# Router logits out of the attention's own products, and a new order of the attention step (linear attention and a mixture of experts, one Trainium2 core)

## The chip, the core and the metric

The kernel runs on 1 core of one Trainium2 chip. The metric is the device time of one execution in microseconds (us). A time is the median of several runs; a profile is one execution more, with a span (first to last instruction) and a time of its own.

## What is computed

One layer over T = 4096 tokens of width C = 256, all in float32:

```
qkv = x @ Wqkv + bqkv;  q, k, v = split(qkv)
kq, kk = square(gamma * (y - mean) / (std + 1e-6) + beta)     # for y = q and k
out = causal linear attention of kq, kk, v in 16 heads of 16, divided by its denominators
x1 = layernorm(x + out @ Wo + bo)
logits = x1 @ router_w.T + routing_bias;  probs = sigmoid(logits)      # 8 experts, the best 2
y = shared FFN(x1) + sum of the two experts' FFN(x1), by normalised probs     # silu(g) * u, then down
result = layernorm(x1 + y)
```

The products of x and of the FFNs are split by hand in a high and a low part (fp32r operands, three products for one). The router's logits are wanted in full float32, as they pick the experts.

## The kernel before

The tokens are 32 tiles of 128 rows (`tiles`), the width is two halves of 128. A first stage handles attention, one tile a step; a second one handles the FFNs: 26 tiles of the shared FFN (`own_step`), 71 tiles of routed slots (`routed_step`), and the last 6 tiles of the shared FFN. In between POOL (GpSimd) scatters each x1 row to the slots of its two experts (52 indirect DMAs, `send`).

There is no scheduler. Each engine has its own queue, executed in order, and the order is written by hand: `step(near)` exists once for each engine. In step n, `near(0)` (`now`) is tile n, `after` is n + 1, `second` is n + 2, `third` is n + 3, `last` is n - 1 and `before_last` is n - 2; the work of several tiles overlaps in a step. Engines meet by semaphores alone. In one step:

- TensorE (PE), line 783: `score(now)`; `values(after)` (x times the values' weights); `turn_x1(before_last)` (x1 transposed); `turn_inverses(last)`; `qk(second)`; `project(last)` (times Wo); `turn_qk(after)`; `attend(now)`, `denominators(now)`, `sums(now)`; `logit(before_last)` (x1T times the router). The next step's `score` follows.
- VectorE (DVE), line 1369: `denominator`, two `add_state`, `den_inverses` of `last`; `logit_out(third_last)`; `mask(now, 0)`; `attn_out(last)`; `mask(now, 1)`; `qk_stats(second)`; `residual(last)`; `qk_moments(second)`; `x1_stats(last)`; `key_sums(after, 0)`; `x1_moments(last)`; `key_sums(after, 1)`; `qk_inverses(second)`; `x1_inverse(last)`; `qk_shift(second)`; `x1_shift(last)`.
- ScalarE (ACT), line 1039: `spread_inverses(last)`; `put_bias(second)`; `numerators(last)`; `copy_v(after)`; `copy_x1T(before_last)`; `split_x_hi(third)`; `features(after)` (four squares into `kerT`); `qk_std(second)`; `x1_std(last)`; `key_rows(after)`; `normalise(second)`; `make_x1(last)`.
- POOL, line 530: `affine_keys(after)` (two instructions); `residual_input(now)` (x plus bias, `xb_sb`); `low_x(third)`; `pair_queries(after)` (two); `products(after)`. In steps 12, 14 and 24 `split_shared_lo` is added.

Four orders matter here. PSUM bank 5 holds both the transposed inverses that `attn_out(last)` reads and the destination of `turn_qk(after)`, so `turn_qk` waits for `attn_out` (`wait(pe, attn_done, i - 1)`), as `project` does for its input. `put_bias(second)` writes the bank that `qk(second)` adds onto, and needs `normalise` of the tile ahead to be done with it. `attend` needs both masks. `x1_inverse` and `x1_shift` are a reciprocal of 128x1 and

```
dve.scalar_tensor_tensor(out=ln_shift[:, :], in0=ln_moments[:, 0:1], scalar=-1.0, in1=ln_inv[:, :],
                         op0=ALU.mult, op1=ALU.mult)
```

Behind the last step the queues go on by hand with the rest of tile 31, the first three FFN tiles and the routing (a chain of small DVE instructions by `link`, each waiting for the one ahead), whose end, `position_done`, lets POOL start the scatter. The first routed tile can be read when the scatter has landed.

## Time and profile before

| what | value |
|---|---|
| time, median of 3 runs | 845.28 us (844.32 to 846.28) |
| the profiled execution's own time | 839.14 us |
| its span | 837.4 us |
| mean granted TensorE clock | 0.986 |
| PE busy | 789.2 us (94%) |
| DVE busy | 603.1 us (72%) |
| ACT busy | 469.5 us (56%) |
| POOL busy | 403.9 us (48%) |

Busy time is the time in which an engine executes something, whether or not anyone waits for it; matmuls are pipelined, so their durations overlap. What an instruction costs in a full queue is the distance from its start to the next one's start. PEld is TensorE's weight load, which runs ahead of the matmul. The attention stage ends at about 294 us of the span, the scatter runs from 334 to 428 us, and the routed FFNs follow.

### The profile page before, as it was taken

What the parts mean: (1) busy time and instruction counts of PE and PEld (TensorE: products, weight loads), DVE (VectorE), ACT (ScalarE), POOL (GpSimd) and SP (SyncE); (2) the same over time, 40 slices, a digit from 0 to 9 for tenths busy, and PEclk for the clock granted to TensorE, in tenths of its full rate; (3) what the DMA queues carried; (4) which work ended last, traced back from release to release, by engine and by line L of the source; (5) the groups of instructions that cost most, each with busy time, mean ns of one, the idle gap of its engine ahead of it and who ended that gap; (6) DMA issues with size and microseconds to landing.
All of it is one profiled execution on the core that took longest, in us unless ns stands there. A gap on an engine that the chain in (4) does not pass through costs nothing.

```text
span 837.4 us, 21594 instructions
## 1 busy us (share of the span) xinstructions
PE 789.2 (94%) x6680; PEld 655.4 (78%) x6680; DVE 603.1 (72%) x1511; ACT 469.5 (56%) x1015; POOL 403.9 (48%) x551
## 2 busy tenths in 40 slices
PE   6999999999999979999989999999999999999981
PEld 4677777777777758888878888888888888888870
DVE  6788888888888847666556776767666766776565
ACT  5576676666666552555435555555555555555534
POOL 6455556655565300788733444444444444444305
PEclk9999999999999998999999999999999999999996
DMA  4544412113110120676533333333333333333365
GB/s 126 215 191 156 133 52 65 52 52 90 52 39 21 59 76 26 197 216 210 178 116 76 52 51 56 60 51 51 59 56 52 52 51 62 54 51 52 66 211 202
DMA packets 54739, 77.22 MB, mean 92 GB/s; under 512 B 6784, under 2 KB 47616, under 8 KB 53504
## 3 DMA queue, kind: packets, MB, share of 16 engines
q1 hardware_dynamic: 35168, 45.35, 16.8%
q0 software_dynamic: 13296, 17.87, 12.5%
q10 hardware_dynamic: 6192, 12.85, 5.3%
q8 instruction: 58, 0.95, 0.5%
q14 instruction: 25, 0.20, 0.1%
HBM read 39.39 MB, written 36.66 MB: 91 GB/s over the span
## 4 chain that ended last, share of the span: by engine, by line
PE 46%; POOL 10%; DVE 5%; issue 5%; DMA 3%; ACT 3%; ACTq 0%; SPq 0%; POOLq 0%; DVEq 0%
PE psum L776 22%; PE psum L880 13%; POOL slot_rows L569 9%; PE psum L861 4%; DMA in_sb<-slot_rows 3%; PE psum L761 2%; PE psum L640 1%; PE psum L735 1%; DVE f_stats L1663 1%; POOL sum_rows L606 1%; ACT hT_hi L1135 1%; PE psum L694 1%; DMA own_sb<-sum_rows 1%; DVE h_sb L1367 0%; PE psum L677 0%
## 5 line engine op out<-in xcount | busy, mean ns | idle before, releaser
L1569 DVE TENSOR_TENSOR down_lo<-down_sb,down_hi 128x1024 fp32r<-128x1024 f32 x71 | 87.0, 1226 | 85.7 <-ACT down_hi L1146 85.7
L880 PE MATMUL psum<-down_hi,hT_hi 128*128 128x256 f32 x412 | 125.5, 305 | 6.6 <-DVE hT_lo L1360 6.6
L606 POOL DMA_INDIRECT sum_rows<-y_sb,back_index x71 | 111.7, 1574 | 23.2 <-issue 23.2
L1146 ACT ACTIVATE down_hi<-down_sb 128x1024 fp32r x71 | 75.2, 1059 | 75.6 <-PE psum L880 75.6
L880 PE MATMUL psum<-down_hi,hT_lo 128*128 128x256 f32 x412 | 115.5, 280 | 0.0
L880 PE MATMUL psum<-down_lo,hT_hi 128*128 128x256 f32 x412 | 115.4, 280 | 0.0
L562 POOL TENSOR_TENSOR turn<-ones 128x1 f32<-128x1 f32 x71 | 23.0, 325 | 178.5 <-ACT y_sb L1156 164.6
L1016 ACT ACTIVATE in_hi<-psum 128x256 fp32r<-128x256 f32 x103 | 39.6, 384 | 104.8 <-PE psum L761 104.8
L1367 DVE TENSOR_TENSOR h_sb<-psum,h_sb 128x512 f32<-128x512 f32 x103 | 71.1, 691 | 27.5 <-PE psum L776 14.5
L776 PE MATMUL psum<-up_all,in_hi 128*128 x284 | 87.9, 391 | 0.0
L1360 DVE TENSOR_TENSOR hT_lo<-psum,hT_hi 128x512 fp32r<-128x512 f32 x103 | 70.7, 686 | 22.2 <-ACT hT_hi L1135 22.2
L880 PEld LDWEIGHTS psum<-down_hi,hT_hi 128*128 128x128 f32 x412 | 78.0, 189 | 8.9 <-DVE hT_lo L1360 7.1
L1275 DVE TENSOR_TENSOR scores<-psum,causal 128x1024 f32<-128x1024 f32 x64 | 78.1, 1221 | 8.6 <-PE psum L677 7.0
L1135 ACT ACTIVATE hT_hi<-psum 128x512 fp32r<-128x512 f32 x103 | 60.4, 586 | 36.7 <-PE psum L861 36.7
L880 PEld LDWEIGHTS psum<-down_lo,hT_hi 128*128 128x128 f32 x412 | 78.4, 190 | 0.1
L880 PEld LDWEIGHTS psum<-down_hi,hT_lo 128*128 128x128 f32 x412 | 78.1, 190 | 0.0
L1023 ACT ACTIVATE h_sb<-psum 128x512 f32<-128x512 f32 x103 | 61.8, 600 | 26.4 <-PE psum L776 21.0
L569 POOL DMA_INDIRECT slot_rows<-x_all,position_i x52 | 61.7, 1186 | 16.1 <-issue 15.2
L966 ACT ACTIVATE kerT<-psum,gb_sb 128x128 f32<-128x128 f32 x128 | 48.2, 456 | 37.8 <-PE psum L664 37.8
L500 POOL TENSOR_TENSOR q_pair<-kerT,head_of_pair 128x256 f32<-128x256 f32 x64 | 42.1, 678 | 55.2 <-ACT kerT L966 55.2
L861 PE MATMUL psum<-ident,h_sb 128*128 128x128 f32 x412 | 62.6, 275 | 3.7 <-DVE h_sb L1367 3.6
L776 PEld LDWEIGHTS psum<-up_all,in_hi 128*128 128x128 f32 x284 | 53.3, 188 | 11.6
(200 smaller groups left out, 2077.7 us busy)
## 6 DMA issues: line engine op xcount, KB each, us to landing
slot_rows<-zero_rows SPq DMA_DIRECT2D x8, 1174.5 KB, 5.4
in_sb<-slot_rows SPq DMA_DIRECT2D x71, 130.5 KB, 2.6
xT_sb<-xT SPq DMA_DIRECT2D x32, 128.0 KB, 3.6
x_sb<-x SPq DMA_DIRECT2D x32, 128.0 KB, 2.0
down_sb<-ffn_w SPq DMA_DIRECT2D x8, 512.0 KB, 3.9
gate_raw<-ffn_w ACTq DMA_DIRECT2D x8, 512.0 KB, 4.4
up_raw<-ffn_w ACTq DMA_DIRECT2D x8, 512.0 KB, 4.4
own_sb<-sum_rows SPq DMA_DIRECT2D x16, 256.0 KB, 6.1
```

What stands on the lines that cost most here:

```text
L569: pool.indirect_dma_start(out=slot_rows, in_=x1_row(Tile(0, n)), in_offset=None, out_offset=bass.IndirectOffsetOnAxis(ap=position_i[:, k, ...
L606: pool.indirect_dma_start(out=sum_rows, in_=y_sb[:, b, :], in_offset=None, out_offset=bass.IndirectOffsetOnAxis(ap=back_index[:, m % 4:m % ...
L776: mm = pe.matmul(dst, x_part[:, b, a, :], w[:, words], start=a == 0 and n == 0, stop=a == halves - 1 and n == 2)
L861: mm = pe.transpose(hT_ps[:, m, :], h_sb[:, m * P:(m + 1) * P], ident[:, :])
L880: mm = pe.matmul(y_ps(i, t.parity == 0), h_part[:, m, :], w[:, m * C:(m + 1) * C], start=m == 0 and n == 0, stop=m == inner - 1 and n == l ...
L1023: act.activation(h_sb[:, :], src, ACT.Silu).then_inc(silu_done, 1)
L1135: act.activation(hT_hi[:, :, :], hT_ps, ACT.Copy).then_inc(hT_done, 1)
L1146: act.activation(down_hi[:, :], words_of_expert, ACT.Copy).then_inc(part_hi_done, 1)
L1275: dve.tensor_tensor(scores[:, b, n * hpg:(n + 1) * hpg, :], score_ps[:, n * 2:n * 2 + 2, :].rearrange("p j (h t) -> p (j h) t", t=P), caus ...
L1360: dve.tensor_tensor(hT_lo[:, :, :], hT_ps, hT_hi[:, :, :].bitcast(F32), ALU.subtract).then_inc(hT_lo_done, 1)
L1367: dve.tensor_tensor(h_sb[:, :], src, h_sb[:, :], ALU.mult).then_inc(h_done, 1)
L1569: dve.tensor_tensor(down_lo[:, :], words_of_expert, down_hi[:, :].bitcast(F32), ALU.subtract).then_inc(part_lo_done, 1)
```

## The change

The logits are linear in the sum res = x + attention @ Wo + bo, since x1 = res * inv + shift for each row: logits = inv * (res @ R) + shift * (column sums of R) + bias, with R the transposed router weights. Now res @ R comes as 8 more columns of `res`: the router's columns are appended to the values' weights (x @ R, twice, to fill 16 columns), and Wo @ R and bo @ R, computed once at the start by 6 transposes and 8 small products, are appended to Wo and bo. `turn_x1`, `copy_x1T`, `logit` and `logit_out` go. A scaled copy on ACT (`make_logits`) and a second addition on POOL come in each step, three DVE instructions once behind the last step. `wo_ps` and `v_ps` now share columns of bank 7. The orders of DVE, ACT and PE in a step change, and so does the order behind the last step. The diff, cut to its core:

```diff
-        wo_ps, v_ps = bank[7][:, 0:C], bank[7][:, C:2 * C]
+        router_ps = bank[6][:, 0:4 * E].rearrange("p (n e) -> p n e", e=E)
+        wo_ps, v_ps = bank[7][:, 0:C + E], bank[7][:, 0:C + 2 * E]
```

POOL, `residual_input`:

```diff
-                pool.tensor_tensor(xb_sb[:, b, :], x_sb[:, b, :], bo_sb[:, :], ALU.add).then_inc(xb_done, 1)
+                pool.wait_ge(v_copied, i + 1)
+                pool.tensor_tensor(xb_sb[:, b, C:], x_logits(b), bo_sb[:, C:], ALU.add)
+                pool.tensor_tensor(xb_sb[:, b, 0:C], x_sb[:, b, :], bo_sb[:, 0:C], ALU.add).then_inc(xb_done, 1)
```

PE, `values` and the two new functions (6 transposes; 8 products with 8 columns):

```diff
-                products_of_x(v_ps, t, slice(2 * C, 3 * C)).then_inc(v_mm, 1)
+                products_of_x(v_ps, t, slice(2 * C, 3 * C + 2 * E)).then_inc(v_mm, 1)
...
+            def turn_out_rows():
+                pe.wait_ge(ker_done, 2 * halves)
+                rows = (wo_sb[:, 0, 0:C], wo_sb[:, 1, 0:C], bo_sb[:, 0:C])
...
+            def route_out_rows():
+                pe.wait_ge(router_copied, 2)
```

PE, `step`, and behind the last step:

```diff
-                if before_last:
-                    turn_x1(before_last)
+                if now.index == 0:
+                    route_out_rows()
                 if last:
                     turn_inverses(last)
...
                 if second:
                     qk(second)
+                if after:
+                    turn_qk(after)
                 if last:
                     project(last)
-                if after:
-                    turn_qk(after)
...
-                if before_last:
-                    mm = logit(before_last)
                 mm.then_inc(group_mm, 1)
...
-            turn_x1(Tile(0, tiles - 2))
+            turn_in(Tile(0, 1))
             product(Tile(0, 0), None, UP, up_ps)
             turn_inverses(last)
-            turn_in(Tile(0, 1))
+            pe.wait_ge(num_copied, tiles)
+            product(Tile(0, 1), None, GATE, second_gate_ps)
             project(last)
```

ACT, the new function; its `step`, in which `put_bias(second)` stood behind `spread_inverses`, and `key_rows`, `normalise(second)` and `make_x1(last)` at the end; and behind the last step:

```diff
+            def make_logits(t):
+                i = t.index
+                act.wait_ge(ln_inv_done, i + 1)
+                act.activation(logits[:, i, :], res[:, C:], ACT.Copy, scale=ln_inv[:, :]).then_inc(logit_done, 1)
...
                 if last:
                     spread_inverses(last)
                     numerators(last)
                 if after:
                     copy_v(after)
                 if third:
                     split_x_hi(third)
+                if second:
+                    key_rows(after)
...
+                if before_last:
+                    make_logits(before_last)
+                    make_x1(before_last)
                 if after:
+                    features(after, KEYS)
+                if second:
+                    qk_std(second)
+                if after:
+                    features(after, QUERIES)
...
+                    normalise(second)
+                if third:
+                    put_bias(third)
                 if last:
                     x1_std(last)
...
-            act.wait_ge(logit_done, tiles)
+            act.wait_ge(logits_ready, 1)
             act.activation(flat(probs), flat(logits), ACT.Sigmoid).then_inc(probs_done, 1)
+            act.activation(std[:, 0:1], eps_ln[:, :], ACT.Silu)
+            copy_h(Tile(0, 1))
             silu(Tile(0, 2))
             copy_in(Tile(0, 3))
-            copy_h(Tile(0, 1))
```

DVE, `step`, and behind the last step:

```diff
-                if third_last:
-                    logit_out(third_last)
                 mask(now, 0)
+                if before_last:
+                    x1_inverse(before_last)
+                    x1_shift(before_last)
+                mask(now, 1)
                 if last:
                     attn_out(last)
-                mask(now, 1)
                 if second:
                     qk_stats(second)
                     dve.wait_ge(stats_done, second.index * 2 + 2)
+                if after:
+                    key_sums(after, 0)
+                if second:
+                    qk_moments(second)
                 if last:
                     residual(last)
                 if second:
-                    qk_moments(second)
+                    qk_inverses(second)
+                    qk_shift(second)
                 if last:
                     x1_stats(last)
                     dve.wait_ge(ln_stats_done, last.index + 1)
                 if after:
-                    key_sums(after, 0)
+                    key_sums(after, 1)
                 if last:
                     x1_moments(last)
...
+            dve.wait_ge(ln_shift_done, tiles)
+            link(dve.tensor_tensor(shift_part, over_experts(ln_shift), over_tiles(router_sum), ALU.mult))
+            link(dve.tensor_tensor(shift_part, shift_part, over_tiles(router_bias_sb[:, :]), ALU.add))
+            dve.wait_ge(logit_done, tiles)
+            dve.tensor_tensor(logits, logits, shift_part, ALU.add).then_inc(logits_ready, 1)
+            hidden(Tile(0, 0))
...
             best_of(probs, max1)
+            first_of(onehot1)
+            low_h(Tile(0, 1))
             hidden(Tile(0, 2))
             low_in(Tile(0, 3))
-            second_choice()
+            link(dve.scalar_tensor_tensor(out=rest, in0=onehot1, scalar=-4.0, in1=probs, op0=ALU.mult, op1=ALU.add))
             sum_y(Tile(0, 0))
-            low_h(Tile(0, 1))
             best_of(rest, max2)
+            low_h(Tile(0, 2))
             sum_y(Tile(0, 1))
-            low_h(Tile(0, 2))
             members()
```

## Rows read from the trace of the kernel before

**Rows 1.** The profile's page: span, and shares of the chain that ended last.

```profile
span 837.4 us, 21594 instructions
...
PE 46%; POOL 10%; DVE 5%; issue 5%; DMA 3%; ACT 3%; ACTq 0%; SPq 0%; POOLq 0%; DVEq 0%
```

**Rows 2.** Timeline, DVE: first mask of steps 3 and 29 (start us, duration us, instruction).

```profile
45.70 1.23 DVE L1275 TENSOR_TENSOR scores<-psum,causal 128x1024 f32<-128x1024 f32 x1 [0.41 <-PE psum L677]
...
272.60 1.23 DVE L1275 TENSOR_TENSOR scores<-psum,causal 128x1024 f32<-128x1024 f32 x1 [0.41 <-PE psum L677]
```

**Rows 3.** Timeline, PE and ACT in step 16, from its score to the next one's.

```profile
158.07 0.74 PEld L677 LDWEIGHTS psum<-q_pair,kerT 32*128 32x128 f32 x16
...
160.61 0.19 PEld L640 LDWEIGHTS psum<-wqkv_hi,xT_hi 128*128 128x128 f32 x1 [0.29 <-ACT psum L952]
...
161.88 0.85 PEld L735 LDWEIGHTS psum<-wo_sb,attnT 128*128 128x128 f32 x4
...
163.61 1.51 ACT L966 ACTIVATE kerT<-psum,gb_sb 128x128 f32<-128x128 f32 x4 [1.18 <-PE psum L664]
...
166.15 0.52 PEld L748 LDWEIGHTS psum<-router_sb,x1T_sb 128*128 128x128 f32 x4
...
166.69 0.74 PEld L677 LDWEIGHTS psum<-q_pair,kerT 32*128 32x128 f32 x16
```

**Rows 4.** Timeline, DVE in the same step: masks, `attn_out`, `qk_stats`.

```profile
159.28 1.23 DVE L1275 TENSOR_TENSOR scores<-psum,causal 128x1024 f32<-128x1024 f32 x1
...
161.05 0.61 DVE L1307 SCALAR_TENSOR_TENSOR attnT<-num_sb,bv_eps,psum 128x128 f32<-128x128 f32 x2 [0.55 <-ACT num_sb L984]
...
161.58 1.22 DVE L1275 TENSOR_TENSOR scores<-psum,causal 128x1024 f32<-128x1024 f32 x1
...
162.71 0.76 DVE L1250 BATCH_NORM_STATS2 stats<-psum 128x6 f32<-128x256 f32 x2
```

**Rows 5.** Timeline, two DVE instructions of few elements beside a POOL instruction each.

```profile
166.16 0.72 POOL L527 TENSOR_TENSOR prod<-kerT,ksumT 128x256 f32<-128x256 f32 x1
...
166.45 0.44 DVE L1267 SCALAR_TENSOR_TENSOR shift<-moments,inv_std 128x2 f32<-128x2 f32 x1
...
285.71 1.26 POOL L500 TENSOR_TENSOR q_pair<-kerT,head_of_pair 128x256 f32<-128x256 f32 x2 [5.14 <-ACT kerT L966]
...
286.66 0.32 DVE L1343 SCALAR_TENSOR_TENSOR ln_shift<-ln_moments,ln_inv 128x1 f32<-128x1 f32 x1
```

**Rows 6.** Durations by line (ns min/median/max): `x1_shift`, `qk_shift`, `x1_inverse`.

```profile
L1343 DVE SCALAR_TENSOR_TENSOR ln_shift<-ln_moments,ln_inv x32: 145/146/319, 34.9 to 300.2; 128x1 f32<-128x1 f32 x32
...
L1267 DVE SCALAR_TENSOR_TENSOR shift<-moments,inv_std x32: 160/442/453, 11.5 to 278.9; 128x2 f32<-128x2 f32 x32
...
L1339 DVE RECIPROCAL ln_inv<-ln_std x32: 140/143/164, 34.6 to 300.0; 128x1 f32<-128x1 f32 x32
```

**Rows 7.** Timeline, POOL in step 16: `affine_keys` begins, `residual_input`.

```profile
159.35 0.75 POOL L491 TENSOR_TENSOR k_affine<-qkn,gk_sb 128x256 f32<-128x256 f32 x1 [1.15 <-ACT qkn L947]
...
160.86 0.74 POOL L511 TENSOR_TENSOR xb_sb<-x_sb,bo_sb 128x256 f32<-128x256 f32 x1
```

**Rows 8.** Timeline, PE in step 30, where `project` waits for `attn_out`, to the next score.

```profile
282.87 0.73 PEld L735 LDWEIGHTS psum<-wo_sb,attnT 128*128 128x128 f32 x4 [0.94 <-DVE attnT L1307]
...
287.78 0.74 PEld L677 LDWEIGHTS psum<-q_pair,kerT 32*128 32x128 f32 x16
```

**Rows 9.** Timeline, start: PE's wait ahead of `qk(2)`.

```profile
19.18 0.50 PE L640 MATMUL psum<-wqkv_hi,xT_hi 128*128 128x512 f32 x1 [1.47 <-ACT psum L952]
```

**Rows 10.** Timeline, PE: `down(1)` behind the last step, and the first routed tile.

```profile
314.53 0.29 PEld L880 LDWEIGHTS psum<-down_hi,hT_hi 128*128 128x128 f32 x1 [5.46 <-DVE hT_lo L1360]
...
432.49 0.44 PE L761 MATMUL psum<-ident,in_sb 128*128 128x128 f32 x2 [2.98 <-DMA in_sb<-slot_rows]
```

**Rows 11.** Two stretches: length, busy PE, PEld, DVE, ACT, POOL; PE clock, DMA share, GB/s.

```profile
280.00:310.00 30.00, 27.30 (x268) 20.83 (x260) 17.92 (x52) 15.03 (x34) 3.19 (x5) 1.00 0.11 37
310.00:330.00 20.00, 15.38 (x84) 13.68 (x85) 13.90 (x36) 5.59 (x11) 0.00 (x0) 0.83 0.21 73
```

More of the change, by code:

```diff
@@ L224, in post_ln_block @@
         slot_number = room(slot_tiles)
+        shift_part = picked
+        ln_shift = room(tiles)
+        router_sum = room(E)
         with ExitStack() as place:
@@ L661, in turn_qk @@
                 wait(pe, attn_done, i - 1)
-                wait(pe, x1T_done, i - 2)
+                if isinstance(i, int) and i == 1:
+                    pe.wait_ge(router_copied, 2)
                 for n in range(2 * halves):
@@ L689, in attend @@
                 wait(pe, num_copied, i)
+                if isinstance(i, int) and i == 0:
+                    pe.wait_ge(router_ready, 3)
                 for a in range(halves):
@@ L830, in _ @@
             pe.wait_ge(params_loaded, ALL_PARAMS)
+            turn_out_rows()
             step(steps_at(0, 0))
@@ L839, in _ @@
             last = Tile(0, tiles - 1)
[L840 removed]
+            turn_in(Tile(0, 1))
             product(Tile(0, 0), None, UP, up_ps)
             turn_inverses(last)
[L843 removed]
+            pe.wait_ge(num_copied, tiles)
+            product(Tile(0, 1), None, GATE, second_gate_ps)
             project(last)
[L845 to L847 removed]
+            turn_in(Tile(0, 2))
             pe.wait_ge(res_done, tiles)
             product(Tile(0, 1), None, UP, second_up_ps)
[L850 to L853 removed]
             def turn_h(t):
@@ L957, in copy_v, with features @@
                 wait(act, group_mm, i - 1)
-                act.activation(v_view(v_pair[:, b, :, :]), v_ps.rearrange("p (j r d) -> p j r d", r=2, d=D),
+                wait(act, xb_done, i - 1)
+                act.activation(v_heads(b, slice(0, HEADS + 1)), v_ps.rearrange("p (h d) -> p h d", d=D),
                                ACT.Copy).then_inc(v_copied, 1)
-            def features(t):
+            KEYS, QUERIES = range(halves, 2 * halves), range(halves)
+            def features(t, which):
                 i, b = t.index, t.parity
@@ L964, in features @@
                 wait(act, group_mm, i - 1)
-                for n in (*range(halves, 2 * halves), *range(halves)):
+                for n in which:
                     act.activation(kerT[:, b, n, :], qkT_ps[:, n * P:(n + 1) * P], ACT.Square,
@@ L1043, in step @@
                     spread_inverses(last)
-                if second:
-                    put_bias(second)
-                if last:
                     numerators(last)
@@ L1059, in step @@
                 if second:
-                    qk_std(second)
+                    normalise(second)
+                if third:
+                    put_bias(third)
                 if last:
                     x1_std(last)
-                if second:
-                    key_rows(after)
-                    normalise(second)
-                if last:
-                    make_x1(last)
                 for which in range(3):
@@ L1092, in _ @@
             qk_std(Tile(0, 1))
+            copy_out_rows()
             normalise(Tile(0, 1))
+            put_bias(Tile(0, 2))
             for n in range(FIRST):
@@ L1103, in _ @@
             numerators(last)
-            copy_x1T(Tile(0, tiles - 2))
             copy_in(Tile(0, 1))
+            make_logits(Tile(0, tiles - 2))
+            make_x1(Tile(0, tiles - 2))
+            copy_in(Tile(0, 2))
             x1_std(last)
             act.activation(std[:, 0:1], eps_ln[:, :], ACT.Silu)
+            make_logits(last)
+            silu(Tile(0, 0))
             make_x1(last)
-            silu(Tile(0, 0))
-            copy_x1T(last)
             def load_chunk(j):
@@ L1370, in step @@
                 now, after, second = near(0), near(1), near(2)
-                last, third_last = near(-1), near(-3)
+                last, before_last = near(-1), near(-2)
                 if last:
@@ L1393, in step @@
                 if after:
-                    key_sums(after, 0)
+                    key_sums(after, 1)
                 if last:
                     x1_moments(last)
-                if after:
-                    key_sums(after, 1)
-                if second:
-                    qk_inverses(second)
-                if last:
-                    x1_inverse(last)
-                if second:
-                    qk_shift(second)
-                if last:
-                    x1_shift(last)
             def weight_lo(a, words, n):
@@ L1459, in _ @@
             den_inverses(last)
-            logit_out(Tile(0, tiles - 3))
+            x1_inverse(Tile(0, tiles - 2))
+            x1_shift(Tile(0, tiles - 2))
+            dve.memset(reset_by_expert, 1.0).then_inc(route, 1)
+            low_in(Tile(0, 1))
             attn_out(last)
-            low_in(Tile(0, 1))
             residual(last)
             x1_stats(last)
-            logit_out(Tile(0, tiles - 2))
+            dve.wait_ge(ln_stats_done, tiles)
             x1_moments(last)
+            low_in(Tile(0, 2))
             x1_inverse(last)
             x1_shift(last)
-            dve.memset(reset_by_expert, 1.0).then_inc(route, 1)
             dve.wait_ge(route, 1)
@@ L1472, in _ @@
             dve.wait_ge(route, 2)
-            hidden(Tile(0, 0))
-            logit_out(last)
             chained = [2]
```

131 lines of the change are left out of this document (61 added, 70 removed).

## The prediction

> **What bounds the kernel now.** I read the page first: the profiled execution has a span of 837.4 us (839.14 of its own), and almost half of the chain that ended last is PE [rows 1]. The masks of steps 3 and 29 give the attention step: 226.90 us over 26 steps, 8.73 each [rows 2]; the mask starts between them show two steps of 8.3, three of 9.6 (those with `split_shared_lo` on POOL) and 21 near 8.63. Then one ordinary step on PE, score to score: 8.62 us, in which PE waits only 0.29, for `put_bias` on ACT [rows 3]. So PE's queue is nearly the step. DVE in the same step does mask, `attn_out`, mask, with `attn_out` ended at 161.66 and PE at `project` at 161.88: today `attn_out` is just in time [rows 3, 4]. Behind the attention PE stands 5.46 us before `down(1)`, for DVE; and the first routed tile comes 2.98 us later than PE could take it, for the scatter's DMA [rows 10]. So whatever moves the end of the routing moves the routed FFNs one for one.
>
> **The change, what it takes from PE.** Per step `logit` goes, 0.54 us (166.15 to 166.69), and `turn_x1`, two transposes, about 0.22; the 0.29 of waiting for the bias goes too, as `put_bias(third)` now runs a step ahead [rows 3]. The wider products (272 for 256 columns, 264 for 256) give back some 0.05, scaled by columns. PE's own queue would be 8.62 - 0.54 - 0.22 - 0.29 + 0.05 = 7.62.
>
> **What the new DVE order does with it.** This decides. `turn_qk(after)` still waits for `attn_out(last)`, since both use bank 5, and `attn_out` now stands behind both masks and behind `x1_inverse` and `x1_shift`. From the start of score: the first mask starts at 1.21 (158.07 to 159.28), as it waits for the products; a mask takes 1.13 to the next start (161.58 to 162.71) [rows 3, 4]; the reciprocal and `x1_shift` take 0.14 and 0.15 alone [rows 6], 0.26 with a gap of about 0.03 and the overlap at the end; another mask 1.13; `attn_out` 0.61; 0.05 to PE. That is 1.21 + 1.13 + 0.26 + 1.13 + 0.61 + 0.05 = 4.39. PE by itself would be there at 161.88 - 158.07 - 0.29 - 0.22 + 0.04 = 3.27 [rows 3]. It stands 1.1 us.
>
> From that wait to the next score the nearest case is step 30, in which PE started cold on `project` behind `attn_out`: 4.91 us [rows 8]. It holds `project`, `turn_qk`, `attend`, denominators and sums as the new order does (the first two swapped), and besides them `turn_in` (0.22) and `logit` (0.54); less these, 4.15. The step cannot be shorter than 4.39 + 4.15 = 8.54, against 8.63. So of 1.05 us taken from PE hardly 0.1 reaches the step.
>
> **x1_shift beside POOL.** It reads two SBUF operands. `qk_shift`, the same instruction on 128x2, takes 0.16 alone and 0.44 as a rule, and its end is that of POOL's `products` (166.89 and 166.88); `x1_shift` itself took 0.32 once, beside `pair_queries`, and again both end together (286.98 and 286.97); the reciprocal is never held (0.164 at most) [rows 5, 6]. Today `x1_shift` stands behind `qk_shift`, when POOL has just ended. Where will it stand? About 2.5 us after score (1.21 + 1.13 + 0.17). POOL then runs `products(after)` of the step before, two `affine_keys`, the new small addition and the large one, without a gap, as their other inputs are long there: 0.69, then 1.51 for the two [rows 7], about 0.17 for the small one (estimate: it moves 8 columns), then 0.74. `products` starts when the second `key_sums` ends. I put that at 4.1 us behind the cold start of `turn_qk`: first feature on ACT after 0.67 (estimate: four transposes and the semaphore; today it starts at 163.61, waiting for them [rows 3]), first `key_sums` 0.58 later, then moments, residual, std on ACT, `qk_inverses`, `qk_shift` held by `pair_queries`, `x1_stats` and the second `key_sums`, together about 2.9 by the new queue's order (estimates from the same step). That is 0.05 before the next score, so `products` begins near 0, `affine_keys` at 0.7, the small addition at 2.2, the large one at 2.4, ended at 3.15. `x1_shift`, due at 2.5, falls into the large one and ends with it at 3.1 to 3.2 instead of 2.65: 0.45 more. Bounds: 0.0 if it slips in ahead, 0.65 if POOL has just begun. I take 0.45, as the estimate puts the addition's start only 0.1 ahead of the request. The ordinary step is then 8.54 + 0.45 = 9.0.
>
> The Trainium skill (SBUF — State Buffer, "SBUF: two separate sides") has the pair of ports that DVE and GpSimd share as an exclusive lock, held for the whole instruction by whoever starts first, and counts DVE instructions with two SBUF inputs among its users. By that rule too `x1_shift` waits for the addition to end; a mere sharing of bandwidth would double 0.15 and leave the step at 8.7. Rows 5 agree with the lock.
>
> **The sum.** (1) Start: `turn_out_rows`, six transposes, some 0.8, delays the first score by about 0.3; `route_out_rows` is eight products of 8 columns; `logit`, two such, took 0.54, so 2.2, of which the wait of 1.47 ahead of `qk(2)` hides most [rows 3, 9]. Together +1.0; bounds 0.5 and 2.5. The three small copies, and ACT's two copies of rows, lie beside PE's work. (2) 26 steps: 26 x 9.0 = 234.0, and 1.5 for the three with POOL's long instruction (today they cost 1 us each; a part is now in the hold already), 235.5 against 226.9: +8.6. (3) Steps 29 to 31: step 29 like the others; step 30 8.8, as POOL has no keys then and `x1_shift` is free but `turn_in` is there; step 31 again waits for `attn_out` behind the second mask, where today it does not. 25.7 against 22.8 from the score of step 29 (271.39) to the last denominators (294.2): +2.9. (4) Behind them. Today ACT does the sigmoid, waits for PE, loads Silu's table again and does `silu(2)`; DVE's `hidden(2)` waits for that, and `low_h(1)` stands behind it and five more. PE restarts at 314.53 after 5.46 idle, at 1.2 GHz for a part of the 20 us whose mean clock is 0.83 [rows 10, 11]. New, counted from the end of the last denominators (294.2 today): `silu(0)` ends at 8.2, as today, since residual, statistics and table load in front of it are the same, and the logits' three DVE instructions end at 8.2 too; `hidden(0)` 8.9; `turn_h(0)` and `gate_up(2)` to 12.5; `down(0)` to 14.0; `turn_h(1)` to 14.6; then `copy_h(1)` 0.6 and `low_h(1)` 0.7. By then ACT has done the sigmoid and loaded Silu's table (14.1), and DVE the first choice, five instructions of 0.46 (15.0). So `down(1)` starts at 16.0 instead of 20.3, and what follows runs at 2.4 GHz, some 1.1 more. The routing chain, whose first choice now lies in DVE's gap, ends earlier by as much: its second choice has to wait for nothing new. -5.4; bounds -3 (a wait that I miss in this hand-made order) and -6.5 (all of the idle and the clock). (5) FFNs: nothing, both the scatter and PE's shared tiles shift by (4), so the 2.98 wait stays.
>
> +1.0 + 8.6 + 2.9 - 5.4 = +7.1, worked out on the profiled execution (839.14). The median of 3 runs is 0.7% above it; I add the same difference to it: 845.3 + 7.1 = 852.4.
>
> What is hidden: ACT's queue has room for `make_logits` and the wider `copy_v`. In the new order `make_x1` ends about 4 us after score, and `features` is due at 5.5; `spread_inverses` ends at 1.3, `turn_inverses` needs it at 2.0. Bank 7, now shared, adds no wait: `values(after)` needs the residual of two steps ago, `project` the `copy_v` done at 2.6. SP's loads of x and xT wait for `xb_done` and `x_lo_done` and shift with the steps, one transfer each. Were these covers gone, each addition would cost 0.2 to 0.4 a step.
>
> **Rivals.** A. `x1_shift` slips past POOL in each step (`key_sums` ends 0.15 later than I put it, so that the small addition is the one that runs). Step 8.54: 26 steps give 222.0 + 2.9 = 224.9, -2.0; the tail +2.4, start +1.0, behind -5.4: -4.0, 841.3. For it: the margin is 0.1 us in a chain of fifteen estimates. Against: POOL's block of 3.1 us covers 2.5 wherever it begins within 0.5, and a hold by another of its instructions is as long. It ends on the other side of no change; the sign turns at a step of 8.73 (+0.2 of hold), where -5.4 pays for the rest. B. The wait at `turn_qk` is no wait, and PE's saving arrives whole: 26 x (8.73 - 7.7) = -27, and 2 to 5 behind: about 814. Against: the semaphore and 2.3 us of masks, whose lengths do not vary. C. More is lost: a second hold (`split_shared_lo`, 2.4 us long), or PE's clock falls as it idles 1.6 us in each step; at 9.3 a step, +15: 860. Against: with 0.94 idle in step 30 the granted clock stayed at 1.00; for: with 5.46 idle it did not [rows 8, 10, 11]. D. Hold and gain cancel, 843.6 to 847.
>
> **Numbers.** The forecast (+2 to +12.7) 0.58; A 0.25; B 0.04; C 0.06; D 0.07. Range 840 to 858: it takes in A and the forecast's own 847 to 858, and leaves out B and C. Within 0.2% (1.7 us, about what these runs can tell from no change): D and a little of A, 0.11. Faster: the rest of A, and B, 0.28. Slower: 0.61.
>
> **What would show it.** Each step: `attn_out` starting 3.9 to 4.3 us behind score's first weight load; PE idle over 1 us ahead of `turn_qk`, put down to DVE `attnT`; `x1_shift` near 0.6 us long and ending with POOL's `xb_sb`; mask starts 9.0 apart. At the start PE 1 us late at `qk(2)`; behind the last step an idle of about 1 us in place of 5.46. I am wrong if the masks are under 8.7 apart or `x1_shift` takes 0.15; or if the gain behind the steps is much off 5.4.

## The result and the profile after

The changed kernel takes 853.3 us (median of 4 runs, 851.41 to 855.86) against 844.8 us for the kernel before on the same chip: a ratio of 1.0101, 95% interval 1.0065 to 1.0138. It is slower by 8.5 us; 852.4 had been predicted. The profiled execution took 851.41 us, span 849.7, against 839.14 and 837.4 [rows 1]: 1.9 us under the median of after and 5.7 us under that of before, so that the two traces differ by 12.3 us in place of 8.5.

The page of after: span, busy engines, and the shares of the chain that ended last.

```profile
span 849.7 us, 21242 instructions
...
PE 772.3 (91%) x6510; PEld 633.8 (75%) x6510; DVE 603.0 (71%) x1482; ACT 474.5 (56%) x1021; POOL 406.1 (48%) x583
...
PE 55%; POOL 17%; issue 12%; DVE 8%; DMA 4%; ACT 3%; DVEq 0%; POOLq 0%; SPq 0%; ACTq 0%
```

The first masks of steps 3 and 29, from the timeline of DVE, which answer to [rows 2]:

```profile
48.96 1.23 DVE L1308 TENSOR_TENSOR scores<-psum,causal 128x1024 f32<-128x1024 f32 x1 [0.44 <-PE psum L686]
...
282.99 1.23 DVE L1308 TENSOR_TENSOR scores<-psum,causal 128x1024 f32<-128x1024 f32 x1 [0.45 <-PE psum L686]
```

234.03 us over 26 steps, 9.00 each; 8.73 before. The three steps of 9.6 are gone: every one of the 26 takes 8.9 to 9.1.

Step 16 on PE, DVE and POOL (start, duration, instruction, idle before it), for [rows 3, 4, 7]:

```profile
164.73 1.15 PE L686 MATMUL psum<-q_pair,kerT 32*128 32x256 f32 x16
...
168.04 0.40 PE L648 MATMUL psum<-wqkv_hi,xT_lo 128*128 128x512 f32 x1
169.66 0.63 PE L673 MATMUL psum<-ident,qkn 128*128 128x128 f32 x4 [1.23 <-DVE attnT L1340]
170.13 1.06 PE L746 MATMUL psum<-wo_sb,attnT 128*128 128x264 f32 x4
...
165.94 1.22 DVE L1308 TENSOR_TENSOR scores<-psum,causal 128x1024 f32<-128x1024 f32 x1 [0.31 <-PE psum L686]
167.08 0.15 DVE L1373 RECIPROCAL ln_inv<-ln_std 128x1 f32<-128x1 f32 x1
167.38 0.49 DVE L1377 SCALAR_TENSOR_TENSOR routing<-ln_moments,ln_inv 128x1 f32 x1 [0.16 <-DVE ln_inv L1373]
167.79 1.21 DVE L1308 TENSOR_TENSOR scores<-psum,causal 128x1024 f32<-128x1024 f32 x1
168.93 0.59 DVE L1340 SCALAR_TENSOR_TENSOR attnT<-num_sb,bv_eps,psum 128x128 f32<-128x128 f32 x2
...
167.12 0.74 POOL L519 TENSOR_TENSOR xb_sb<-x_sb,bo_sb 128x256 f32<-128x256 f32 x1
```

Read it from the bottom: POOL's large addition ends at 167.86, `x1_shift` (L1377, one column) at 167.87, so that the second mask starts at 167.79 (starts and ends overlap by some 0.1), `attn_out` at 168.93, 4.20 us behind score, and PE, done with `qk` at 168.44, stands 1.23 before `turn_qk` (L673). The next score starts at 173.77, 4.11 behind `turn_qk`.

Behind the last step, PE: `turn_h(0)`, `down(1)` and the first routed tile, for [rows 10]; then busy times and clock of four stretches (PE clock third from the right), for [rows 11]:

```profile
316.63 0.66 PE L874 MATMUL psum<-ident,h_sb 128*128 128x128 f32 x4 [2.33 <-DVE h_sb L1396]
...
324.92 0.39 PE L893 MATMUL psum<-down_hi,hT_hi 128*128 128x256 f32 x1 [1.26 <-DVE hT_lo L1389]
...
443.84 0.69 PE L781 MATMUL psum<-ident,in_sb 128*128 128x128 f32 x2 [5.25 <-DMA in_sb<-slot_rows]
```

```profile
303.00:313.00 10.00, 8.51 (x80) 6.08 (x81) 4.69 (x16) 2.32 (x7) 0.00 (x0) 1.00 0.17 55
313.00:319.00 6.00, 3.67 (x16) 2.73 (x15) 3.88 (x12) 4.60 (x9) 0.00 (x0) 0.91 0.12 44
319.00:325.00 6.00, 4.74 (x26) 3.92 (x24) 3.18 (x8) 3.98 (x7) 0.00 (x0) 0.81 0.10 10
325.00:331.00 6.00, 5.58 (x32) 4.67 (x33) 5.52 (x13) 1.20 (x2) 0.00 (x0) 1.00 0.54 208
```

The 5.46 of idle ahead of `down(1)` are 1.26, but PE now also stands 2.33 ahead of `turn_h(0)`, and its clock still falls afterwards: the mean is 0.91, then 0.81.

**Where the 12.3 us between the two traces arise.** To the first mask of step 3: 48.96 - 45.70 = +3.3, of which 0.9 is the start of the very first mask (18.76 and 17.83). 26 steps: +7.1. From the score of step 29 to the start of the last denominators: 25.2 against 22.4, +2.8. From there to the ranks' first product (330.18, and 321.06 before): 23.2 in place of 27.3, -4.1. From the first indirect DMA to the first routed tile: 100.2 against 98.1, +2.2. The rest +1.0. The 2.2 and the 0.9 go with the execution and not with the kernel, as the traces of the other versions below show.

### The profile page after: what moved, and what is told of

It is laid out like the page before. It is cut to its first block, busy times and chain, and to the rows that moved or that the text cites. A ratio compares the mean times of both kernels' runs of the same rounds, so it can differ in the third digit from the quotient of the medians.

```text
span 849.7 us, 21242 instructions
## 1 busy us (share of the span) xinstructions
PE 772.3 (91%) x6510; PEld 633.8 (75%) x6510; DVE 603.0 (71%) x1482; ACT 474.5 (56%) x1021; POOL 406.1 (48%) x583
## 4 chain that ended last, share of the span: by engine, by line
PE 55%; POOL 17%; issue 12%; DVE 8%; DMA 4%; ACT 3%; DVEq 0%; POOLq 0%; SPq 0%; ACTq 0%
PE psum L796 21%; PE psum L893 12%; POOL slot_rows L577 9%; PE psum L874 4%; PE psum L648 3%; PE psum L705 2%; DMA in_sb<-slot_rows 2%; PE psum L686 2%; PE psum L781 2%; PE psum L746 2%; DVE scores L1308 2%; PE psum L710 1%; PE psum L673 1%; POOL q_pair L506 1%; DVE attnT L1340 1%
## 5 line engine op out<-in xcount | busy, mean ns | idle before, releaser
L506 POOL TENSOR_TENSOR q_pair<-kerT,head_of_pair 128x256 f32<-128x256 f32 x64 | 37.9, 613 | 103.4 <-ACT kerT L982 103.4
L982 ACT ACTIVATE kerT<-psum,gb_sb 128x128 f32<-128x128 f32 x128 | 50.9, 449 | 45.7 <-PE psum L673 45.7
L577 POOL DMA_INDIRECT slot_rows<-x_all,position_i x52 | 62.8, 1209 | 16.1 <-issue 15.2
L796 PE MATMUL psum<-gate_hi,in_hi 128*128 x142 | 62.0, 437 | 0.0
```

What stands on the lines that cost most here:

```text
L577: pool.indirect_dma_start(out=slot_rows, in_=x1_row(Tile(0, n)), in_offset=None, out_offset=bass.IndirectOffsetOnAxis(ap=position_i[:, k, ...
L796: mm = pe.matmul(dst, x_part[:, b, a, :], w[:, words], start=a == 0 and n == 0, stop=a == halves - 1 and n == 2)
```

## The experiments

Twelve kernels, each compared with the kernel before on its chip. In all of them "step" is the distance of first masks, counted from step 3 to step 29.

**1. `attn_out` early.** From after:

```diff
                 mask(now, 0)
+                if last:
+                    attn_out(last)
                 if before_last:
                     x1_inverse(before_last)
                     x1_shift(before_last)
                 mask(now, 1)
-                if last:
-                    attn_out(last)
```

> The kernel after, with attn_out of the last tile put back directly behind the first mask on DVE, then x1_inverse and x1_shift, then the second mask. Nothing is left out. If the place of attn_out is what costs the step, attn_out ends 3.1 us behind the start of score and PE, which is at turn_qk 3.55 us behind it (168.04 + 0.24 - 164.73 in the trace of after), no longer waits for it; PE's queue by itself is then 3.55 + 4.11 = 7.66 us a step, and DVE's queue, 7.8 us from first mask to the last moments with a wait of 0.63 in it, is about as long. I expect steps of 7.8 us (7.6 to 8.1) in place of 9.00, no row of a wait for attnT ahead of turn_qk, and a total 29 x 1.2 = 35 us under that of after: 819 us (812 to 828). x1_shift is then asked for about 3.1 us behind score, where POOL has ended the large addition of residual_input and begun low_x, and should be held by low_x instead, 0.5 to 0.8 long. The rival, that something else (POOL's block, a bank, ACT's order) sets the 9.0 us, gives steps of 8.7 or more, over 842 us.

Measured: 828.6 us (ratio 0.9795, 0.9750 to 0.9841). Step 8.28: the ordinary ones alternate between 7.85 and 8.2, those around the shared weights' splits take 8.6 to 9.6. PE's waits for `attnT` at `turn_qk`, 34.3 us in 30 steps of after, are gone but for one of 0.8. The place of `attn_out` is the cost. The size was missed by 9 us: DVE's queue has no gap left in the ordinary steps, and the splits come up as the next bound. `x1_shift` was 0.49 to 0.56 long there, beside `low_x` as expected.

**2. POOL's addition behind `low_x`.** From after, in POOL's step:

```diff
-                if near(-1):
-                    residual_input(now)
                 if third:
                     low_x(third)
+                if near(-1):
+                    residual_input(now)
```

> The kernel after, with POOL's two additions of residual_input placed behind low_x in its step. low_x waits for ACT's xT_hi, which ends 2.84 us behind score (167.16 + 0.41 - 164.73), so POOL should stand idle from the end of affine_keys (2.27) to then, and x1_shift, asked for at about 2.5 to 2.65, finds it idle. Nothing is left out. If x1_shift is long because POOL's addition holds it, it is now 0.15 long in place of 0.49, the second mask starts about 0.35 earlier, the step is 8.65 us (8.55 to 8.75) and the total 29 x 0.35 = 10 us less than after: 843 us (840 to 846). The rival, that x1_shift takes this long by itself or by its wait for the reciprocal, gives no change: 9.0 us a step, 853 us.

Measured: 848.75 us (1.0044, 1.0021 to 1.0068), step 8.83, 8.82 in the ordinary ones. DVE and POOL in one step:

```profile
166.11 0.15 DVE L1373 RECIPROCAL ln_inv<-ln_std 128x1 f32<-128x1 f32 x1
166.42 0.16 DVE L1377 SCALAR_TENSOR_TENSOR routing<-ln_moments,ln_inv 128x1 f32 x1 [0.16 <-DVE ln_inv L1373]
166.60 1.22 DVE L1308 TENSOR_TENSOR scores<-psum,causal 128x1024 f32<-128x1024 f32 x1
...
166.68 0.74 POOL L490 TENSOR_TENSOR xT_lo<-xT_sb,xT_hi 128x256 fp32r<-128x256 f32 x1 [0.64 <-ACT xT_hi L1062]
```

The hold is real: with POOL idle the same instruction takes 0.16. But it is worth 0.18 a step and not the 0.35 expected, and 8.82 is what is left without it, more than the 8.73 of before.

**3. The x1 pair last.** From after: DVE's order first mask, `attn_out`, second mask, x1 pair; on ACT `features(after, KEYS)` ahead of `make_logits` and `make_x1`.

> The kernel after, with DVE's order first mask, attn_out, second mask, x1_inverse, x1_shift; and on ACT the two KEYS features ahead of make_logits and make_x1, so that they need not wait for the later x1_shift. Nothing is left out. x1_shift is asked for some 4.3 us behind score, when POOL has ended its block (3.83) and not begun pair_queries, so it should take 0.15 and hold nothing. Theory: PE does not wait for attn_out, steps 7.7 us (7.6 to 8.0), total 817 us (811 to 826). If it is shorter than the kernel with the pair ahead of the second mask by 0.1 to 0.5 us a step, the hold still counted there; if both are alike, PE's own queue (7.66) or DVE's is the bound of both. The rival as there: 8.7 a step or more, over 842 us.

Measured: 822.5 us (0.9724, 0.9675 to 0.9773). Step 8.06; ordinary 7.7 and 7.9; `x1_shift` 0.16 long. 6 us less than run 1, 0.22 a step. Two orders differ between the two runs (the x1 pair on DVE, the KEYS features on ACT), so the 0.22 is not the price of the hold alone.

**4. The kernel before with `attn_out` behind both masks.**

```diff
                 mask(now, 0)
-                if last:
-                    attn_out(last)
                 mask(now, 1)
+                if last:
+                    attn_out(last)
```

> The kernel before with one line moved: attn_out behind both masks instead of between them. Nothing is left out. attn_out then ends about 4.1 us behind score (1.21 + 1.13 + 1.13 + 0.6) in place of 3.6, and PE, at project 3.8 us behind it today with 4.8 us to go from there, gets it at 4.2. Theory: a step of 8.95 us (8.85 to 9.15) in place of 8.73, PE idle 0.3 to 0.5 ahead of project, put to DVE attnT; 29 x 0.25 = 7 us more, 852 us (848 to 858): the new place of attn_out alone costs about what the whole change costs in the steps. The rival, that attn_out has room there, gives 845 us and no wait.

Measured: 851.4 us (1.0054, 1.0029 to 1.0079), step 8.83 (8.95 expected), with the wait where it was expected:

```profile
166.07 1.13 PE L735 MATMUL psum<-wo_sb,attnT 128*128 128x256 f32 x4 [0.27 <-DVE attnT L1307]
```

The steps explain 2.7 us of the 6.4; 2.6 more are in the start of that execution (first mask of step 3 at 48.33 for 45.70), which run 12 speaks of. What matters: `attn_out` behind the second mask makes PE wait in before too. The step is then DVE's way to the end of `attn_out` plus what PE has left behind it. Here that is 4.13 us from score to `project` and 4.69 from there to the next score; in run 2 it is 4.72 to `turn_qk`, as the x1 pair stands in the way, and 4.11 behind it, as `logit` is gone. That both add up to 8.82 or 8.83 is chance.

**5. No routing rows at the start.** From after, without `turn_out_rows`, `route_out_rows`, `copy_out_rows`, `routes_of_out`, so that the logits lack the part of the attention's output:

```diff
-            turn_out_rows()
             step(steps_at(0, 0))
...
+            dve.memset(wo_sb[:, :, C:], 0.0).then_inc(router_ready, 1)
```

> The kernel after without the preparation at the start: turn_out_rows and route_out_rows on PE, copy_out_rows and routes_of_out on ACT are left out, and the router columns of Wo and of its bias, and router_sum, are set to zero by three small memsets on DVE, so that the logits lack the part that comes from the attention's output. The steps are as in after. By the traces, the first mask of step 3 starts 3.26 us later in after than in before; the prediction gave the start 1.0 us. If the preparation is what that costs, the mask of step 3 starts near 46 us in place of 48.96, and the total is 3 us less than after: 850 us (849 to 851.5). If most of it is something else (the new order of the steps on ACT and DVE in steps 0 to 2, the first load of xT), it gives 1 us or less: 852.5 us.

Measured: 851.7 us (1.0076, 1.0053 to 1.0098), an interval that overlaps that of after: the total doesn't settle it. In the trace step 0 is 8.34 long in place of 9.38, 1.04 less. In the other traces that have the preparation (runs 1 to 3 and 7 to 11) step 0 takes 8.78 to 9.20, so it costs 0.4 to 1.0 there. Step 1 is then 12.57 in place of 11.88: the load of xT that it needs was issued 0.7 us earlier (31.63 and 32.32) and landed no earlier (ACT goes on at 34.48 and 34.31), and step 3 begins at 48.73, 0.2 earlier.

**6. The new order behind the last step alone, on before.**

```diff
             act.activation(flat(probs), flat(logits), ACT.Sigmoid).then_inc(probs_done, 1)
+            act.activation(std[:, 0:1], eps_ln[:, :], ACT.Silu)
+            copy_h(Tile(0, 1))
             silu(Tile(0, 2))
...
             best_of(probs, max1)
+            first_of(onehot1)
+            low_h(Tile(0, 1))
             hidden(Tile(0, 2))
```

> The kernel before with the new order behind the last step alone: ACT loads Silu's table again right behind the sigmoid and does copy_h(1) ahead of silu(2); DVE makes the first choice and low_h(1) ahead of hidden(2), and low_h(2) ahead of sum_y(1). Nothing is left out. The prediction gave this part of the change 5.4 us less; between the traces of before and after it is 4.1 us, counted from the end of the last denominators to the end of the members. Alone on before I expect PE's wait ahead of down(1) to fall from 5.46 to 1 to 2 us and 4 us less in all: 841 us (839.5 to 842). If the gain needs the attention's new order too (logits made by ACT, no logit of the last tile on PE), it is 2 us or less: 843 us.

Measured: 841.3 us (0.9946, 0.9926 to 0.9966), 3.9 less by the medians and 4.6 by the ratio. PE, and the clock:

```profile
312.42 0.38 PE L880 MATMUL psum<-down_hi,hT_hi 128*128 128x256 f32 x1 [1.26 <-DVE hT_lo L1361]
317.68 0.70 PE L901 MATMUL psum<-routing 128*128 128x256 f32 x2 [0.42 <-DVE routing L1590]
```

```profile
310.00:316.00 6.00, 4.74 (x35) 4.19 (x34) 5.22 (x13) 2.27 (x6) 0.00 (x0) 1.00 0.60 193
```

The ranks start 22.1 us behind the start of the last denominators (295.59), against 27.3 before and 23.2 in after: 5.2 us earlier. Here `down(1)` starts 16.8 behind the same point, no idle between the last step and the ranks is over 1.5, and the clock stays at 1.00. In after it starts at 18.0, with a clock of 0.91 and 0.81 on the way. Run 9, whose order behind the last step is that of after, shows what this clock costs: PE waits as long for `turn_h(0)`, but the clock stays at 1.00, `down(1)` starts at 16.4 and the ranks at 21.7 (last denominators at 273.01):

```profile
282.68 0.66 PE L878 MATMUL psum<-ident,h_sb 128*128 128x128 f32 x4 [2.33 <-DVE h_sb L1404]
...
289.44 0.38 PE L897 MATMUL psum<-down_hi,hT_hi 128*128 128x256 f32 x1 [1.26 <-DVE hT_lo L1397]
...
294.71 0.70 PE L918 MATMUL psum<-routing 128*128 128x256 f32 x2 [0.44 <-DVE routing L1623]
```

```profile
279.00:285.00 6.00, 3.67 (x18) 2.75 (x17) 3.88 (x12) 4.55 (x9) 0.00 (x0) 1.00 0.13 46
285.00:291.00 6.00, 4.74 (x36) 4.30 (x35) 4.68 (x11) 4.03 (x7) 0.00 (x0) 1.00 0.29 77
```

Runs 1 and 8 are like run 9 (2.33, 1.00, 21.7); runs 2, 3, 5, 7, 10 and 11 are like after (2.33, then a granted clock of 0.50 from 12 to 14 us behind the last denominators, ranks at 23.2 to 23.3).

**7. `qk_shift` behind `x1_stats`.** From run 3, on DVE:

```diff
                     qk_inverses(second)
-                    qk_shift(second)
                 if last:
                     x1_stats(last)
+                if second:
+                    qk_shift(second)
```

> The kernel of the run with x1_inverse and x1_shift last (822.5 us), with qk_shift placed behind x1_stats on DVE instead of ahead of it. Nothing is left out. In that run DVE has no gap left in a step of 7.8 to 7.9 us, and qk_shift takes 0.62 in each, asked for in the moment in which POOL's first q_pair starts and ended with it. Behind x1_stats (0.40) it is asked for 0.2 us before that q_pair ends: it should last some 0.3, begin 0.4 later, end at the same time, and DVE gains 0.35 to 0.4 a step. Theory of the lock and of DVE as the bound: the ordinary step is then PE's, 7.66 to 7.75, and the total 29 x 0.15 to 0.2 = 4 to 6 us less: 817.5 us (815 to 820). If POOL's second q_pair gets ahead of it instead, it ends 0.6 later and the step is 0.2 or more longer: 828 us. If DVE is not the bound, nothing changes.

Measured: 822.5 us (0.9705, 0.9658 to 0.9752), as run 3. DVE and POOL:

```profile
167.88 0.42 DVE L1364 BATCH_NORM_STATS2 ln_stats<-res 128x6 f32<-128x256 f32 x1
168.22 0.40 DVE L1300 SCALAR_TENSOR_TENSOR shift<-moments,inv_std 128x2 f32<-128x2 f32 x1
168.54 0.91 DVE L1319 TENSOR_TENSOR_SCAN ksumT<-ones,ksumT,kerT 128x128 f32<-128x128 f32 x1
...
167.99 1.18 POOL L506 TENSOR_TENSOR q_pair<-kerT,head_of_pair 128x256 f32<-128x256 f32 x2 [2.37 <-ACT kerT L982]
```

4 to 6 us less had been expected. `qk_shift` is held 0.2 shorter, as meant, but the scan of `key_sums`, 0.48 long alone and also fed with two SBUF operands, now falls into the second `q_pair` and is held to 0.91. `x1_stats`, with one operand, runs beside `q_pair` unhindered. The hold moved on; what the expectation missed is that the next instruction in the queue falls beside POOL in its turn.

**8. The shared weights' splits moved, whole.** From run 7: `split_shared_lo` on POOL ahead of `pair_queries`, `split_shared_hi` on ACT ahead of the KEYS features.

> The kernel of the run before this one, with split_shared_lo on POOL placed behind low_x, ahead of pair_queries, in its three steps, and split_shared_hi on ACT ahead of the KEYS features instead of at the end of the step. Nothing is left out. In the run with the x1 pair last, the two steps at each of the three places are 8.6 and 9.1 to 9.4 long where the others are 7.8: 6.6 us in all, PE waiting 0.8 for inv_rows behind shared_hi and 0.9 for the features, which wait for key_rows and affine_keys behind the 2.4 us of shared_lo. In POOL's own gap (2.3 us between low_x and q_pair) and ACT's (0.85 ahead of KEYS) they should cost 0.2 each: 5 us less than the run before this one, 812.5 us (810 to 816). If the gaps are not there, no difference.

Measured: 831.3 us (0.9820, 0.9781 to 0.9858), 9 more than run 7, where 812.5 had been expected. DVE and POOL in step 12:

```profile
124.27 2.23 DVE L1377 SCALAR_TENSOR_TENSOR routing<-ln_moments,ln_inv 128x1 f32 x1 [0.16 <-DVE ln_inv L1373]
...
124.13 2.36 POOL L524 TENSOR_TENSOR shared_lo<-shared_raw,shared_hi 128x1024 fp32r<-128x1024 f32 x1
```

An instruction on one column is held for 2.1 us, until 126.50, when POOL's ends (126.49). Step 12 takes 10.5, and step 23 13.2, as ACT waits for the weights of `down` ahead of features that others need.

**9. The same in pieces.** From run 3: twelve pieces of 256 columns on POOL, six of 512 on ACT, one a step, in those places; the weights of `down` from step 25.

> The kernel of the run with the x1 pair last (822.5 us), with the splits of the shared weights cut up: on POOL twelve pieces of 256 columns, one a step behind low_x (steps 12 to 19 and 27 to 30), in place of three of 1024 at the end of a step; on ACT six pieces of 512 columns ahead of the KEYS features in place of three of 1024 at the end of a step. Nothing is left out. The kernel with whole splits in these places came out 9 us slower than without the move: its trace shows x1_shift held 2.23 us, to the end of shared_lo, and ACT waiting for the weights of down ahead of the features. A piece of 256 columns should take 0.74 on POOL, as low_x does, start as x1_shift ends and be over before the scan of key_sums; a piece on ACT 0.57 in a gap of 0.85. If the hold by one long instruction and the missing gap were the cause, these pieces cost 0.1 each or less and 5 us of the 6.6 come back: 817.5 us (815 to 820). If POOL's work has no room in a step of 7.8 us in any form, 822.5 or more.

Measured: 817.9 us (0.9694, 0.9653 to 0.9735), as expected. Step 7.89; the steps with a piece of POOL's take 8.1 every second time, as `x1_shift` is held 0.73 by it.

**10. Pieces, and xT earlier.** SP's order in the first steps:

```diff
+            load_xT(Tile(0, 3))
             for n in range(ZERO_FILLS):
-                load_xT(Tile(0, n + 3))
+                if n + 1 < ZERO_FILLS:
+                    load_xT(Tile(0, n + 4))
                 load_x(Tile(0, n + 2))
```

> The kernel of the run before this one, with SP's load of xT for tile n + 4 issued ahead of load_x(n + 2) and the fill of slot_rows in the first steps, not behind them. Nothing is left out. In every profiled execution so far ACT waits 4.7 to 5.9 us for xT in step 1, as SP holds it back behind load_x, which waits for xb_done of step 0, and behind a fill of 1174 KB. Without that wait steps 1 and 2 should be near 9 and 8 us in place of 11.9 and 9.5: 3.5 us less than the run before this one, 814 us (811 to 817).

Measured: 813.7 us (0.9629, 0.9592 to 0.9665), as expected: 3.7% under the kernel before, the best of the versions. Steps 1 and 2 take 7.63 and 8.13 in place of 12.0 and 9.6.

**11 and 12. That order of loads alone, on after and on before.**

> The kernel after with the same earlier load of xT and nothing else. Nothing is left out. The first mask of step 3 should start at 18.8 + 9.4 + 9.0 + 9.0 = 46.2 us in place of 48.96, and the total be 2.8 us less: 850.5 us (849 to 852). Together with the next run it tells what of the 3.3 us between the starts of before and after is a matter of when a load landed.

> The kernel before with the same earlier load of xT and nothing else. Nothing is left out. Before, the first mask of step 3 started at 45.7, 47.6 and 48.3 us in three profiled executions of the same start, from 17.8, 18.6 and 18.5 for that of step 0, so about 2 us of spread come from the load. Without the wait for xT the steps 0 to 2 should be 8.3 us each: step 3 at 17.8 to 18.6 + 24.9 = 43 to 43.5 and the total 2 to 3 us less, 842.5 us (840.5 to 844). The difference to after, counted from the first mask of step 0, is then 27.4 - 24.9 = 2.5 us, of which 1.04 is the preparation of the routing rows (9.38 - 8.34 for step 0, with and without it) and 1.4 the two longer steps; if it is 1.0, the longer steps do not count at the start.

Measured: on after 849.1 us (1.0049, 1.0023 to 1.0075), the mask of step 3 at 43.46; on before 845.7 (1.0005, 0.9981 to 1.0029), no gain where 2 to 3 us had been expected. There the 2.5 us won in step 1 (7.55 for 10.09) were lost in step 2, 14.19 long for 9.49: ACT's queue stood while it issued the load of the shared weights (start, duration):

```profile
33.52 4.30 ACTq L1099 DMA_DIRECT2D shared_raw<-ffn_w  x1
...
37.92 0.41 ACT L997 ACTIVATE inv_rows<-inv_den 128x256 f32<-128x256 f32 x1 [2.97 <-issue]
...
38.39 0.69 PE L728 MATMUL psum<-ident,inv_rows 128*128 128x128 f32 x2 [2.78 <-ACT inv_rows L997]
```

PE then ran at a granted clock of 0.50 from 38 to 44 us. Steps 0 and 1, in which neither run waits for xT, take 17.10 together on after and 15.85 on before, 1.25 less. What the whole start would cost either kernel without any of these waits is still open.

## Why the prediction was right, and where its sizes were off

**The mechanism.** PE has less to do and waits for `attn_out` instead: shown by the rows of step 16 and, from both sides, by runs 1 and 4. Of the two numbers that made the step of 9.0, both were off and cancelled. The floor without a hold was put at 8.54; run 2 gives 8.82. The term that failed is the x1 pair, "0.26 with a gap of about 0.03": from the start of the reciprocal to that of the second mask it takes 0.49 (166.11 to 166.60), since `x1_shift` waits 0.16 for the reciprocal's semaphore; and from the end of `attn_out` to PE it is 0.14, not 0.05. The way behind it, put at 4.15, is 4.11. The hold was put at +0.45 and counts 0.18 (9.00 - 8.82), as the request comes 0.26 behind the addition's start (167.38 and 167.12). So the rival in which `x1_shift` slips past POOL would not have made a faster kernel: its price of 841.3 rested on the step of 8.54, and 848.75 was measured. Two sums of the prediction are off without changing its forecast: by its own terms PE would be at `turn_qk` at 3.34 and not 3.27 (3.71 in the trace), and the chances of its rivals give 0.25 for faster and 0.64 for slower, not 0.28 and 0.61.

The Trainium skill (SBUF — State Buffer, "SBUF: two separate sides") describes the port pair of DVE and GpSimd as locked for a whole instruction by whoever starts first, and names two SBUF inputs, beside a GpSimd instruction that reads SBUF, as one of the things that make a DVE instruction need it. The 2.23 us of run 8, the scan of run 7 and the untouched `x1_stats` beside it agree.

**The long steps.** 1.5 us were added for the three with `split_shared_lo`; in after they are as long as the others, which is why the 26 steps cost 7.1 and not 8.6. That PE's wait of 1.2 and the later place of the keys' first use hide it is argued from the order; it fits that in the shorter steps of runs 1, 3 and 7, without that wait, the same instructions cost 5.7 to 6.6 us.

**Steps 29 to 31.** +2.9 was predicted, +2.8 measured.

**Behind the last step.** -5.4 was predicted. The order alone gives -5.2 (run 6), and the whole new tail -5.6 in runs 1, 8 and 9, but -4.1 in after. The step that failed is "what follows runs at 2.4 GHz": in after PE ran at the lower of its two clocks for a while behind the wait ahead of `turn_h(0)`, and `down(1)` came at 18.0 instead of 16.4. The wait is not the whole cause. It is 2.33 long in all ten traces with the new tail of after; the clock fell behind it in seven and stayed at 1.00 in three. What decides between them is open; it moves an execution by 1.5 us.

**The start.** +1.0 was predicted and 3.3 measured between the two traces. 0.9 of this is the start of the first mask, which lies between 17.7 and 19.0 in the traces of all versions, a matter of the execution. From the first mask to that of step 3 it is 30.2 in after, and 27.9 and 29.0 in two executions of before's start (run 6 the second): 1.2 to 2.3 more. The preparation was priced about right: 0.4 to 1.0 in step 0 (run 5), and 1.25 over steps 0 and 1 where nothing waits for xT (runs 11 and 12). The step that failed is that SP's loads were put among what is hidden. Steps 1 and 2 are set by the load of xT, stuck behind `load_x` and a fill of 1174 KB; ACT waits 4.7 us for it in before and 4.8 in after, and behind this wait PE's granted clock was 0.50 in both (from 36 to 38 us in before, from 38 to 40 in after; 1.00 throughout in run 11). The preparation reaches this load as well: `load_x` waits for `xb_done` of tile 0, and so for the finished bias row, and is issued 9.8 us behind the first mask in after, 8.7 in run 5 and 8.5 in before.

**The scatter.** No change was predicted. The 2.2 us between the traces are of the execution: POOL's indirect DMAs of `x_all` take 1186 ns on average in one and 1209 in the other, and both values occur on both sides, 1186 in before and in runs 2 and 6, 1209 in after and in runs 3, 4 and 12. No single one takes as long: most of the 64 take 0.97 us and some 1.6 to 2.0, 12 of them in before and 14 in after. Groups by line (busy us, mean ns), before (L569) and after (L577):

```profile
L569 POOL DMA_INDIRECT slot_rows<-x_all,position_i x52 | 61.7, 1186 | 16.1 <-issue 15.2 <-POOL x_all L577 0.8
```

```profile
L577 POOL DMA_INDIRECT slot_rows<-x_all,position_i x52 | 62.8, 1209 | 16.1 <-issue 15.2 <-POOL x_all L585 0.8
```

So the mechanism was right, and 852.4 against 853.3 is in part luck, closer than its terms were: the forecast had 1.5 too much in the steps, took 1.3 more off behind them than the trace of after shows, and put the start up to 2.3 too low; and the start, the clock behind the last step and the scatter each vary by 1 to 2 us from one execution to the next.

## What to carry to other kernels

When work is taken off the busiest engine, ask first which result it will then wait for, and put the producer of that result ahead of everything else in its queue: here the order first mask, `attn_out`, second mask, x1 pair turned a loss of 1.0% into a gain of 2.8% with the same instructions (ACT's KEYS features moved with it). An instruction of one column between two long ones costs its semaphore and whatever the neighbouring engine holds, not its own 0.15 us. Each step made shorter uncovers the next bound (DVE's queue, then the splits, then the loads at the start), so look through the same places again after each gain.

## What was not expected of the hardware

- A hold on a DVE instruction of one column lasts as long as POOL's instruction has to go: 0.49 beside one of 0.74, 2.23 beside one of 2.36, and it passes to the next DVE instruction with two SBUF operands (0.48 to 0.91) if the first is moved away. Two SBUF operands are not the only case: in before `std_eps` (128x2, one SBUF tensor) takes 0.51 in 25 of 32 steps beside `q_pair`, and 0.17 in after.
- A DMA issue on ACT's queue can take 4.30 us (1.75 in before and 0.40 in after, for the same load), and ACT computes nothing meanwhile for 2.97. The Trainium skill (Perfetto Trace Analysis, "DMA Instruction — HWDGE (DVE, Sync)") has the reported time of such an issue run from the moment its semaphores are met until the sequencer is free again, with the wait for the descriptor generator in it; the row agrees, though it is of ACT's queue. It stood beside a fill of 1174 KB and a load of xT on SP's queue.
- Of the 64 indirect DMAs of the scatter on POOL most take 0.97 us, three 1.2 to 1.3, and 12 or 14 of them 1.6 to 2.0: 12 in before and in runs 2 and 6, 14 in the other eleven traces. The two more make 1.8 us.
- The length of an idle alone does not tell whether the granted clock falls. Idles of 1.2 us in every step, and one of 2.18 in step 30, left it at 1.00; behind the same 2.33 ahead of `turn_h(0)` it fell to 0.50 in seven traces and stayed at 1.00 in three (runs 1, 8 and 9).
